# Attention: where the row sums of the exponentials are taken, when the context is normalised, and where two biases are added

### What does this kernel compute?

```python
qkv = x @ Wqkv.T + b_qkv
q, k, v = jnp.split(qkv, 3, axis=-1)            # then 16 heads of 32
scores = jnp.einsum('bqhd,bkhd->bhqk', q, k) * scale + bias
scores = jnp.where(causal, scores, -1000000000.0)
p = jax.nn.softmax(scores, axis=-1)
ctx = jnp.einsum('bhqk,bkhd->bqhd', p, v).reshape(B, S, D)
return ctx @ Wout.T + b_out
```

### What was edited?

GpSimd adds the exponentials of key tiles 1 to 3 onto those of key tile 0, so that one product with ones per head gives the sums of a unit. That product, the inverse and the normalisation move into the next unit (for a batch's last unit, in between its value products); `psc` gets a second bank, and `pt` a buffer for each key tile. The value bias and the output bias are folded into one row ahead of the stage, `bout`, which GpSimd adds to the residual.

```diff
+            if g:
+                found += [("s", g - 1)]
             if not (last and g >= 2):
                 found += [("q", g), ("k", g)]
             if g == 1 and not last:
                 found += [("x", t) for t in range(TB)]
             if not (last and g == 3):
                 found += [("m", g)]
-            if g == 3 and not last:
-                found += [("v", t) for t in range(TB)]
-            if g == 3:
-                found += [("o", t) for t in range(TB)]
-        return found
+        if not last:
+            found += [("v", 0)]
+        found += [("s", NG - 1)]
+        if not last:
+            found += [("v", t) for t in range(1, TB)]
+        return found + [("o", t) for t in range(TB)]
...
-        pt = [sb("pt0", [P, HG, S]), sb("pt1", [P, HG, S - P])]
+        pt = [sb(f"pt{n}", [P, HG, S - n * P]) for n in range(TB)]
...
+                    pe.wait_ge(s_c, 2)
+                    pe.wait_ge(s_br, 16)
+                    pe.wait_ge(s_wl, len(pieces))
+                    pe.wait_ge(s_bvl, 1)
+                    pe.matmul(psx[:, :], ones2, brow, start=True, stop=False)
+                    for k in range(DC):
+                        for p, q in ((0, 0), (0, 1), (1, 0)):
+                            mm = pe.matmul(psx[:, :], bvb[p][:, k, :], wout[q][:, k, :], start=False,
+                                           stop=(k == DC - 1 and p == 1))
+                    mm.then_inc(s_bo, 1)
...
+                    a.wait_ge(s_bo, 1)
+                    a.activation(bout[:, :], psx[:, :], ACT.Copy)
...
-        psc, pss = ps("psc", [P, S]), ps("pss", [P, S])
+        psc = ps("psc", [P, 2, S])
...
+                def add_rows(u):
+                    for kt in range(1, TB):
+                        for j in range(HG):
+                            i = u * 12 + ((kt - 1) * HG + j)
+                            if kt == 1 and j == 0:
+                                g.wait_ge(s_pv, u * 4 + 5)
+                                g.sem_inc(s_spare_g, 1)
+                            if kt > 1:
+                                g.wait_ge(s_z, i - HG + 2)
+                                g.sem_inc(s_spare_g, 1)
+                            g.wait_ge(s_e, u * 16 + (kt * HG + j + 2))
+                            g.tensor_tensor(pt[0][:, j, kt * P:S], pt[0][:, j, kt * P:S], pt[kt][:, j, :],
+                                            ALU.add).then_inc(s_z, 1)
+
+                def add_bias(b):
+                    g.wait_ge(s_xr, b * 16 + 16)
+                    g.sem_inc(s_spare_g, 1)
+                    for t in range(TB):
+                        g.tensor_tensor(x2[:, t, :], x2[:, t, :], bout[:, :], ALU.add).then_inc(s_xb, 1)
...
+                        add_rows(b * NG + g4)
+                    add_bias(b)
                     split_context(b, NG - 1)
                     outputs(b)
...
-                def biased(out, which, lhs, rhs):
-
-                    pe.matmul(out, ones2, brow[:, which, :], start=True, stop=False)
-                    return product(out, lhs, rhs, range(DC), begun=True)
...
-                def context(u, g, kt, part):
-
-                    if part == 0:
-                        pe.wait_ge(s_e, u * 16 + (kt * HG + HG + 1))
-                        if kt == 0 and not below(u, 1):
-                            pe.wait_ge(s_ct, u)
+                        product(out, [lambda k, x=x: x[:, k, t * P:(t + 1) * P] for x in (cth, ctl)],
+                                [lambda k, w=w: w[:, k, :] for w in wout], range(DC)).then_inc(s_w, 1)
+
+                def context(u, g, kt):
+
+                    pe.wait_ge(s_e, u * 16 + (kt * HG + HG + 1))
+                    if kt == 0 and not below(u, 2):
+                        pe.wait_ge(s_ct, u + 1)
                     for j in range(HG):
                         at = (g * HG + j) * HD
-                        mm = pe.matmul((psc, pss)[part][j * HD:(j + 1) * HD, kt * P:S],
-                                       cst[:, C_ONE:C_ONE + HD] if part else vt[:, kt, at:at + HD],
-                                       pt[kt % 2][:, j, 0:S - kt * P], start=(kt == 0), stop=(kt == TB - 1),
+                        mm = pe.matmul(psc[j * HD:(j + 1) * HD, g % 2, kt * P:S], vt[:, kt, at:at + HD],
+                                       pt[kt][:, j, :], start=(kt == 0), stop=(kt == TB - 1),
                                        skip_group_check=True)
-                    if part == 1:
-                        mm.then_inc(s_pv, 1)
+                    mm.then_inc(s_pv, 1)
+
+                def sums(bk, u, g):
+
+                    out = take(bk, "s", g)
+                    pe.wait_ge(s_z, u * 12 + 13)
+                    for j in range(HG):
+                        mm = pe.matmul(out[j * HD:(j + 1) * HD, :], cst[:, C_ONE:C_ONE + HD], pt[0][:, j, :],
+                                       start=True, stop=True, skip_group_check=True)
+                    mm.then_inc(s_w, 1)
...
                         out = take(bk, "q", g)
                         if g == 2:
                             pe.wait_ge(s_wfd, bk.read("x", TB - 1)[1])
-                        project(out, (g + 2) % NG, 0, range(DC)).then_inc(s_w, 1)
+                        project(out, (g + 2) % NG, 0, (0,))
+                    if g:
+                        sums(bk, u - 1, g - 1)
+                    if p_on:
+                        project(out, (g + 2) % NG, 0, range(1, DC)).then_inc(s_w, 1)
...
-                            if kt and j % 2:
-                                context(u, g, kt - 1, j // 2)
+                            if kt and j == 2:
+                                context(u, g, kt - 1)
...
-                    for part in (0, 1):
-                        context(u, g, TB - 1, part)
+                    context(u, g, TB - 1)
 
                 def batch(b):
                     last, bk = whole(b), Bank(b)
                     for g in range(NG):
                         attention(bk, b, g, not (last and g >= 2), not (last and g == 3), g == 1 and not last)
                     if not last:
-                        values(bk, range(TB))
+                        values(bk, (0,))
+                    sums(bk, b * NG + NG - 1, NG - 1)
+                    if not last:
+                        values(bk, range(1, TB))
                     output(bk, b)
...
-                def probability(u, n):
+                def probability(bk, u, g, n):
                     kt, j = n // HG, n % HG
                     a.wait_ge(s_b, u * 16 + (n + 1))
-                    if j == 0:
-                        a.wait_ge(s_pv, u * 4 + kt)
-                    a.activation(pt[kt % 2][:, j, 0:S - kt * P], psb[:, n % 2, 0:S - kt * P],
+                    if n == 0 and not below(u, 1):
+                        a.wait_ge(s_w, bk.number("s", g - 1) + 1 if g else bk.number("s", NG - 1) + (1 - NU))
+                    if j == 0 and kt and not below(u, 1):
+                        a.wait_ge(s_pv, u * 4 + (kt + 1))
+                        a.wait_ge(s_z, u * 12 + 1)
+                    a.activation(pt[kt][:, j, :], psb[:, n % 2, 0:S - kt * P],
                                  ACT.Exp).then_inc(s_e, 1)
 
-                def inverse_sums(u):
-                    a.wait_ge(s_pv, u * 4 + 5)
+                def inverse_sums(bk, u, g):
+                    a.wait_ge(s_w, bk.number("s", g) + 1)
                     if not below(u, 1):
                         a.wait_ge(s_ch, u)
-                    a.activation(ct[:, :], pss[:, :], ACT.Ln).then_inc(s_rs, 1)
-                    a.wait_ge(s_rs, u * 2 + 1)
+                    a.activation(ct[:, :], psw[:, bk.bank("s", g), :], ACT.Ln).then_inc(s_wfa, 1)
+                    a.wait_ge(s_wfa, bk.read("s", g)[0])
                     a.activation(ct[:, :], ct[:, :], ACT.Exp, scale=-1.0).then_inc(s_rs, 1)
...
-                            if n in (1, 7) and not (last and g >= 2):
+                            probability(bk, u, g, n)
+                            if n in (3, 7) and not (last and g >= 2):
...
-                def normalise(u):
-                    v.wait_ge(s_rs, u * 2 + 2)
-                    v.tensor_tensor(ct[:, :], psc[:, :], ct[:, :], ALU.mult).then_inc(s_ct, 1)
+                def normalise(u, g):
+                    v.wait_ge(s_rs, u + 1)
+                    v.tensor_tensor(ct[:, :], psc[:, g % 2, :], ct[:, :], ALU.mult).then_inc(s_ct, 1)
...
-                    v.wait_ge(s_xr, b * 16 + 16)
                     for t in range(TB + 1):
                         if t < TB:
+                            v.wait_ge(s_xb, b * TB + (t + 1))
+                            v.sem_inc(s_spare_v, 1)
                             v.wait_ge(s_w, bk.number("o", t) + 1)
...
+                            if i == 5 and g:
+                                normalise(u - 1, g - 1)
+                            if i in (8, 11) and not (last and g >= 2):
...
-                        normalise(u)
+                        if g == NG - 1:
```

(105 more changed lines are left out.)

6 lines of the change are left out of this document (2 added, 4 removed).

### Where does the old version spend its time?

One profiled execution on the slowest core, in us unless ns is written; L12 is line 12 of the kernel. 1 busy time (PEld: TensorE's weight loads), 2 busy tenths in 40 slices (PEclk: granted clock), 3 DMA queues, 4 the chain that ended last, 5 costly groups with the idle time before them and its releaser, 6 DMA issues. The chain is left out here.

```text
span 2994.7 us, 67665 instructions
## 1 busy us (share of the span) xinstructions
PE 2560.6 (86%) x13156; PEld 1880.3 (63%) x13157; DVE 1419.1 (47%) x3702; ACT 1492.8 (50%) x3700; POOL 1095.5 (37%) x913
## 2 busy tenths in 40 slices
PE   0219999999999368999989899898599999999994
PEld 0117888888888344555555555554278888888883
DVE  8774554555543324443453544434245555555431
ACT  0216666666655314353443534343256666666652
POOL 3434555655555200101011000101245556555552
PEclk9999999999999779988999998998799999999997
DMA  5436877878854423222322323233167777788545
GB/s 154 135 121 161 186 180 181 184 187 190 189 96 56 100 57 76 83 66 84 93 78 85 86 81 76 70 79 86 67 168 176 187 187 173 186 193 197 97 54 144
DMA packets 184823, 377.86 MB, mean 126 GB/s; under 512 B 37629, under 2 KB 88701, under 8 KB 184482
## 3 DMA queue, kind: packets, MB, share of 16 engines
q0 software_dynamic: 76416, 168.58, 29.0%
q1 hardware_dynamic: 97440, 198.30, 22.5%
q10 hardware_dynamic: 10882, 10.14, 1.2%
HBM read 236.63 MB, written 126.88 MB: 121 GB/s over the span
## 5 line engine op out<-in xcount | busy, mean ns | idle before, releaser
L504 POOL DMA_INDIRECT x_rows<-f_ob,f_it x320 | 510.0, 1594 | 578.9 <-ACT f_ob L651 234.9
L554 PE MATMUL f_psg<-f_wh,f_xh 128*128 x1280 | 535.5, 418 | 4.4 <-DVE f_idle L715 2.2
L554 PE MATMUL f_psg<-f_wh,f_xl 128*128 x1280 | 505.2, 395 | 0.0
L554 PE MATMUL f_psg<-f_wl,f_xh 128*128 x1280 | 502.6, 393 | 0.0
L496 POOL DMA_INDIRECT f_xg<-xn_rows,f_it x320 | 353.4, 1104 | 112.3 <-issue 92.3
L1330 DVE CUSTOM_DVE_ANT_0 a_psa<-a_psa,cst 128x384 f32<-128x384 f32 (+3 forms) x512 | 250.5, 501 | 205.2 <-PE a_psa L1106 192.8
L1233 ACT ACTIVATE a_pt<-a_psb 128x256 f32<-128x256 f32 (+3 forms) x512 | 212.5, 435 | 265.0 <-PE a_psb L1159 260.3
L1025 POOL CAST a_cth<-a_ct 128x512 fp32r<-128x512 f32 x32 | 19.5, 610 | 815.9 <-DVE a_ct L1350 725.7
L651 ACT ACTIVATE f_ob<-f_pso,f_wcol 128x512 f32<-128x512 f32 x320 | 220.5, 689 | 192.7 <-PE f_pso L568 192.4
L722 DVE TENSOR_TENSOR f_xl<-f_psx,f_xh 128x512 fp32r<-128x512 f32 x320 | 221.3, 692 | 138.3 <-ACT f_xh L632 138.2
L554 PEld LDWEIGHTS f_psg<-f_wh,f_xl 128*128 128x128 f32 x1280 | 241.9, 189 | 57.6
(11 more groups left out here) (189 smaller groups left out, 4401.7 us busy)
## 6 DMA issues: line engine op xcount, KB each, us to landing
f_wraw<-w_in SPq DMA_DIRECT2D x128, 768.0 KB, 6.7
a_stq<-a_qk SPq DMA_DIRECT2D x128, 144.0 KB
a_stk<-a_qk SPq DMA_DIRECT2D x128, 144.0 KB
r_xt<-x_in SPq DMA_DIRECT2D x32, 256.0 KB, 4.4
xn_rows<-r_xo SPq DMA_DIRECT2D x32, 256.0 KB, 2.9
a_xt<-x_rows SPq DMA_DIRECT2D x8, 1024.0 KB, 5.5
a_x<-x_rows SPq DMA_DIRECT2D x8, 1024.0 KB, 5.4
x_rows<-a_x POOLq DMA_DIRECT2D x8, 1024.0 KB, 5.0
```

The source lines that it names most:

```text
L504: g.indirect_dma_start(x_d, bass.IndirectOffsetOnAxis(it[:, n:n + 1], 0), ob[:, n % OB, :], None, compute_op=ALU.add).then_inc(s_sca[n % O ...
L554: mm = pe.matmul(psg[:, j, :], x[:, j, k, :], w[:, cols], start=(k == 0 and n == 0), stop=(k == DC - 1 and n == 2))
```

### How long did it take before?

| | |
|---|---|
| Time, median of 3 runs | 2989.32 us (2983.1 to 2996.19) |
| Profiled execution, its own time | 2996.35 us |
| Its span | 2994.7 us |
| Attention stage in it (1128 to 2170) | 1042.00 us |
| PE busy over the span | 2560.6 us (86%) |
| DVE, ACT, POOL busy | 1419.1, 1492.8, 1095.5 us |
| Mean granted TensorE clock over the span | 0.943 |

### What happened to the run time?

Change in run time: -2.5%.

The changed kernel takes 2915.16 us (median of 4 runs, 2914.84 to 2917.28) against 2991.83 us before: ratio 0.9749, 95% interval 0.9725 to 0.9773, some 77 us less. The sign and the range were right; the sum, 140 us, was nearly twice the gain.

What follows compares the result with a forecast made beforehand. The prediction took TensorE to bound the attention stage. Its terms, 60 + 20 + 45 + 30 - 15, gave 140 us off 2989, so 2850 us, with 2770 to 2940 as the range.

Steps and rivals of the forecast that it cites:

- GpSimd's lateness: In each unit, GpSimd's adds end 1 to 1.5 us after TensorE wants the sum; up to 40 us, charged at 15.
- TensorE bounds the stage: In the attention stage TensorE sets the pace, busy for 912.61 of 1042.00 us.
- The ones-products of three key tiles: In each of 32 units, dropping the ones-products of key tiles 1 to 3 saves 1.89 us, about 60 us in all.
- The two-row bias matmuls: In the attention stage, removing 64 two-row matmuls of at most 0.505 us each saves 15 to 30 us.
- The wait for the row maxima: At each unit's start, deferred normalisation mostly removes TensorE's 1.57 us wait: up to 50 us, 45 in the sum.
- half clock: After the unit boundary TensorE stays at full clock, returning 20 to 30 of the roughly 100 us half clock costs.
- the other side of the bet: In each unit, slow GpSimd adds beside VectorE make TensorE wait 5 us and its clock fall; near 3020 us; slower 0.10.

### Why was the prediction right in sign and range, and too high in its sum?

The main cause of the measured gain of 77 us is work taken off TensorE, and the deferral, which was to add to it, takes part of it back once GpSimd's adds are there. In a chain of runs: the two biases folded out of the products, alone on the kernel before, gave a ratio of 0.9878 (37 us); GpSimd's adds on top of the fold, with sums and normalisation left at their own unit's end, gave 0.9654 (67 us more); deferring sums and normalisation on top of both gave the change, 0.9749, which is 28 us back (differences of the ratios, of 2992 us). The order matters: put on the fold alone, without the adds, the deferral gave 0.9800, a gain of 23 us, and the adds on top of it 15 us more. Deferral and adds pay in part for the same thing. What makes the deferral a loss beside the adds is a wait of 3.75 us that VectorE meets in each batch's second unit: with GpSimd's inverse deviation moved ahead of its context split, and nothing else, the ratio was 0.9647, 31 us less than the change.

That the time fell inside the range owes something to luck, since two errors worked against each other: for the biases and the adds, GpSimd's lateness taken off, the sum had 65 us and the chain shows 104; for the deferral it had 75 us of gain and the chain shows 28 of loss.

- **TensorE bounds the stage.** Right. It is busy for 817.96 of the stage's 948.64 us after the change, and the terms that took work off it paid.
- **The ones-products of three key tiles, 60 us.** Near in size where the sums stay in their own unit, 67 us, but not all of it for the stated reason. From start to start the three groups took 0.78, 0.57 and 0.33 us in the unit whose timeline stands ahead of the change's result (1322.10, 1324.72 and 1325.74 us), 54 us over 32 units. By units (means over six batches) 4.6 us a batch came in the second unit (26.9 us with the fold alone, 22.3 with the adds), where the mean clock rose from 0.89 to 1.00, and only 0.3 to 1.3 us in each of the others, where TensorE waits for GpSimd's last add, 23.8 us in all. That run also has the second context bank, a buffer for each key tile and the context products' new places; none of these was run alone. Together with the deferral the adds are worth only 15 us (0.9800 without them, 0.9749 with them), because the second unit is then held by the wait for the inverse deviation in either kernel (29.4 and 28.7 us), and in the third unit TensorE waits for exponentials and for GpSimd's last add (0.64 and 0.29 us) for most of the 1.29 us that it saved at the sums. The terms were added up as if each stood alone.
- **The two-row bias matmuls, 15 to 30 us.** Mis-sized: 37 us alone, 50 us when put back into the changed kernel. The prediction went by the matmul's own duration of 505 ns and took it to overlap like its neighbours. The rows of the timeline show the price in the neighbours: starts 0.42 and 0.34 us apart instead of 0.23, a product of 3.42 us instead of 2.8. With an ordinary matmul in the same place the starts stay 0.23 us apart, and the kernel took 2931.49 us instead of 2964.79 with the two-row one (ratios 0.9779 and 0.9909). The wider distance behind is not the two-row form's alone: the first ordinary matmul behind a ones-product is 0.33 us from the next as well (1553.79 to 1554.12 us in the kernel after).
  The Trainium skill's page "TensorEngine Tiling (Array Packing)", section "Key Properties", says that a change of tiling mode drains TensorE. The two wider distances around the two-row matmul agree with that in direction; no run here shows whether the two-row matmul is such a change, what the engine does in between, or other row counts.
- **The wait for the row maxima, 45 us, and half clock, 20 to 30 us, both through the deferral.** This step failed. The wait at a unit's start did shrink, from 1.57 us to 0.3 us in the third unit, which runs at full clock and lost 5 us. But over the stage TensorE's wait for the row maxima is 64.1 us in 62 pieces before and 63.8 us in 44 pieces after, among them 3.9 us in the second unit. TensorE's idle time over the stage rose from 112 to 131 us, and of what half clock costs (the length times what the mean clock lacks of 1.00, the prediction's own way to reckon it) some 17 us came back, an estimate from 0.91 of 1032 and 0.92 of 949 us. With the adds alone and nothing deferred the wait for the row maxima was 45.0 us, though 23.8 us of waiting for GpSimd's last adds then stood beside it. The normalisation was moved from VectorE's idle place to the spot right ahead of the next batch's row normalisation, whose inverse deviation GpSimd takes only after it has split the normalised context. The prediction looked at what the deferral freed at the old place and not at who stands behind it at the new one, in the order of GpSimd's instructions.
- **GpSimd's lateness, 15 us, and the other side of the bet, GpSimd slowed beside VectorE.** The adds took 1003, 726 and 454 ns where 0.96, 0.64 and 0.32 us were estimated, and TensorE waited for the last of them 3.6 us in all with the deferral (0.3 us in the unit shown) and 23.8 us without it (1.20 us in the unit shown), so 15 us was too much for the change. The rival way, adds so slow that TensorE waits 5 us in each unit, did not come; nor did the adds slow VectorE, whose maxima kept their mean, 504 ns against 501.
  The Trainium skill's page "GPSIMD Engine Reference", section "Engine selection", gives an elementwise operation with two inputs as about twice as slow on GpSimd as on VectorE; here the bias add of 128 by 512 took 1290 ns on GpSimd and VectorE's add of the same shape (one operand in PSUM) 691 ns, which agrees, at a factor of 1.9.

What stays open: even with the inverse first, the deferral brings nothing measurable over the adds alone (0.9647 against 0.9654, intervals overlapping). By units it gains in the third and fourth (2.3 and 0.8 us) and loses 2.4 us in the first, where the clock stays low for longer (0.81 against 0.91 on average). In all these kernels TensorE waits some 3.4 to 3.8 us at a time there for the row maxima, with VectorE at the end of the batch before. Why the clock differs behind equal waits was not settled.

### What carries over to other kernels?

Price an operation that you remove by the distance between the starts of its neighbours, not by its own duration: an odd-shaped matmul can cost more in them than in itself. Before work is moved to another place in the order, follow each engine that touches it to its next instruction at the new place, and look for a request that stands behind the moved work in a third engine's order. Terms that relieve the same engine do not add up once another wait holds the unit; the runs with one part alone told more than the whole.

### What did the runs show of the hardware that was not expected?

A matmul with 2 rows among matmuls with 128 rows cost 0.6 us at full clock where an ordinary one of the same 512 columns cost 0.23 us. And a single gap of 3.86 us in TensorE's work was followed by some 6 us at a granted clock of about 0.50, so that the gap cost more than its own length: when it went, with the inverse deviation taken first, the second unit fell by 6.2 us in the batch shown (28.24 to 22.05).
